# Second group's first layers in runs of four, the first group's last sums copied earlier, and the last half finished in two parts

## The diff under test

The second group's back pairs run in another order: two of them stand together behind layers 4 to 7 and behind layer 13, and the ring has six slots instead of four. The first group's copy of its last sums moves from the last step to n = 18, one step of X0 earlier. The second group's last half is copied, turned, added and stored in two parts of two chunks, the turns in banks 5 and 6; each part's store is one DMA for both sequences instead of one for each sequence of the half.

```diff
@@ -62,7 +62,7 @@
 RS_BITS, RS_A, RS_B, RS_C, RS_D = 1595601536.0, -2.42901563461125, 1.2658638376298397, 1.3383844523617254, 1.1492265884538582
 MASK_ROWS = 32
 BIAS_AT, MASK_AT = D, D + MASK_ROWS
-HB = 4
+HB = 6
 VK = 2 * (2 * D + PH)
 
 
@@ -309,13 +309,16 @@
             sp.dma_start(ffn_sb[:, :], ffn).then_inc(ffn_in, 16)
             sp.wait_ge(S["dist_masked"], 2 * B)
             sp.dma_start(rest_in, mrows).then_inc(ffn_in, 16)
-            for g in range(NG):
-                for k in range(2):
-                    sp.wait_ge(S["y_set"], 2 * g + k + 1)
-                    for f in range(NH_):
-                        sp.dma_start(out[2 * g + f, 2 * k * P:(2 * k + 2) * P].rearrange("(c p) d -> p c d", p=P),
-                                     h[:, g, 2 * k:2 * k + 2, f]).then_inc(stored, 16)
-            sp.wait_ge(stored, 2 * 16 * B)
+            for g, k in ((0, 0), (0, 1), (1, 0)):
+                sp.wait_ge(S["y_set"], 2 * g + k + 1)
+                for f in range(NH_):
+                    sp.dma_start(out[2 * g + f, 2 * k * P:(2 * k + 2) * P].rearrange("(c p) d -> p c d", p=P),
+                                 h[:, g, 2 * k:2 * k + 2, f]).then_inc(stored, 16)
+            for n in range(2):
+                c = 2 + n
+                sp.wait_ge(S["y_set"], 4 + n)
+                sp.dma_start(out[2:4, c * P:(c + 1) * P].rearrange("f p d -> p f d"), h[:, 1, c]).then_inc(stored, 16)
+            sp.wait_ge(stored, 16 * (6 + 2))
 
         @block.gpsimd
         def _(pool):
@@ -546,7 +549,11 @@
                     act.wait_ge(S["y_mm"], 8 * g + 4 * k + 4)
                     if g:
                         act.wait_ge(S["yt_mm"], k + 1)
-                    nc.scalar.copy(y_t[:, k], bank[2][:, :]).then_inc(S["y_copied"], 1)
+                    if g and k:
+                        for n in range(2):
+                            nc.scalar.copy(y_t[:, k, 2 * P * n:2 * P * (n + 1)], bank[2][:, 2 * P * n:2 * P * (n + 1)]).then_inc(S["y_copied"], 1)
+                    else:
+                        nc.scalar.copy(y_t[:, k], bank[2][:, :]).then_inc(S["y_copied"], 1)
 
                 for n in range(19):
                     if n == 10:
@@ -557,8 +564,11 @@
                         if at >= HB:
                             act.wait_ge(S["y_mm"], (at - HB) // 2 + 1)
                         nc.scalar.activation(hid[:, at % HB], bank[hid_bank[at % 3]][:, :], ACT.Gelu).then_inc(S["hid_set"], 1)
+                    if n == 18 and g == 0:
+                        copy_y(1)
                     yield
-                copy_y(1)
+                if g:
+                    copy_y(1)
                 yield
 
             follow({"T": token, "P": project, "Q": queries, "C": chunks, "W": weights, "X": experts})
@@ -941,17 +951,31 @@
                         mm = nc.tensor.transpose(bank[turn_bank[g] + k][:, c * P:(c + 1) * P], y_t[:, k, c * P:(c + 1) * P], ident)
                     mm.then_inc(S["yt_mm"], 1)
 
+                def last_turn():
+                    pe.wait_ge(S["y_set"], 2)
+                    for n in range(2):
+                        pe.wait_ge(S["y_copied"], 4 + n)
+                        for c in (2 * n, 2 * n + 1):
+                            mm = nc.tensor.transpose(bank[5 + n][:, c * P:(c + 1) * P], y_t[:, 1, c * P:(c + 1) * P], ident)
+                        mm.then_inc(S["yt_mm"], 1)
+
+                if g:
+                    backs = {3: (0,), 7: (2, 4), 9: (6,), 13: (8, 10), 15: (12, 14)}
+                else:
+                    backs = {n: (n - 3,) for n in range(3, 19, 2)}
                 for n in range(19):
                     if n < 16:
                         hidden(n)
-                    if n >= 3 and n % 2:
-                        back(n - 3)
+                    for first in backs.get(n, ()):
+                        back(first)
                     if g and n == 12:
                         turn(0)
                     yield
                 if g == 0:
                     turn(0)
-                turn(1)
+                    turn(1)
+                else:
+                    last_turn()
                 yield
 
             follow({"T": token, "P": project, "Q": queries, "C": chunks, "W": weights, "X": experts})
@@ -1342,10 +1366,10 @@
                 yield
                 yield
 
-                def output(k):
-                    dve.wait_ge(S["yt_mm"], 2 * g + k + 1)
-                    yt = bank[turn_bank[g] + k][:, :].rearrange("p (c j d) -> p j c d", j=2, d=D)
-                    tiles = slice(4 * k, 4 * k + 4)
+                def output(k, at, count, tiles):
+                    dve.wait_ge(S["yt_mm"], count)
+                    cols = slice((tiles.start - 4 * k) * P, (tiles.stop - 4 * k) * P)
+                    yt = bank[at][:, cols].rearrange("p (c j d) -> p j c d", j=2, d=D)
                     dve.wait_ge(S["y_base"], g + 1)
                     link(nc.vector.tensor_tensor(v8(h[:, g])[:, tiles], yt[:, 1], v8(h[:, g])[:, tiles], ALU.add))
                     nc.vector.tensor_tensor(v8(h[:, g])[:, tiles], yt[:, 0], v8(h[:, g])[:, tiles],
@@ -1357,11 +1381,14 @@
                         dve.wait_ge(S["hx_set"], g + 1)
                         nc.vector.tensor_tensor(v8(h[:, g]), v8(h3[:, g]), bc(tok_mean[:, g], D), ALU.add).then_inc(S["y_base"], 1)
                     if g and n == 12:
-                        output(0)
+                        output(0, 4, 3, slice(0, 4))
                     yield
                 if g == 0:
-                    output(0)
-                output(1)
+                    output(0, 6, 1, slice(0, 4))
+                    output(1, 7, 2, slice(4, 8))
+                else:
+                    output(1, 5, 4, slice(4, 6))
+                    output(1, 6, 5, slice(6, 8))
                 yield
 
             follow({"T": token, "P": project, "Q": queries, "C": chunks, "W": weights, "X": experts})
```

## The computation

```python
h = tok(x, mask, rel_dist, ...)               # neighbours, MLP, layer norm
h = h + attn(layernorm(h), ...)               # holographic attention
h = h + ffn(layernorm(h), ...)

def ffn(x, Wg, bg, W1, b1, W2, b2):           # E = 8 experts, H = 128, K = 2
    gate_scores = x @ Wg + bg
    _, idx = jax.lax.top_k(gate_scores, K)
    mask = jax.nn.one_hot(idx, E, dtype=x.dtype).sum(axis=-2)
    xf = x.reshape(-1, Dv); mf = mask.reshape(-1, E)
    h = jax.nn.gelu(jnp.einsum('td,edh->teh', xf, W1) + b1[None], approximate=False)
    y = jnp.einsum('teh,ehd->ted', h, W2) + b2[None]
    return jnp.einsum('ted,te->td', y, mf).reshape(x.shape)
```

## Baseline

| | |
|---|---|
| time, median of 3 runs | 175.92 us |
| the profiled execution's own time | 175.03 us |
| its span | 173.3 us |
| tensor engine busy (PE) | 145.1 us, 84% |
| vector engine busy (DVE) | 121.9 us, 70% |
| scalar engine busy (ACT) | 76.5 us, 44% |
| chain that ended last, share by engine | PE 60%, DVE 29%, ACT 5%, issue 4% |

### Its profile

How to read it: one execution, slowest core, us unless ns; L and a number is a source line. 1 busy time by engine, 2 the same in 40 slices (tenths; PEclk the granted TensorE clock), 3 DMA queues, 4 the chain that set the end, 5 groups by cost and what they waited for, 6 DMA issues and landing times.

```text
span 173.3 us, 2294 instructions
## 1 busy us (share of the span) xinstructions
PE 145.1 (84%) x781; PEld 85.8 (49%) x781; DVE 121.9 (70%) x348; ACT 76.5 (44%) x126; POOL 15.1 (9%) x41
## 2 busy tenths in 40 slices
PE   5799999999923974999768968469999999699981
PEld 2273744547922224668657435146558535344520
DVE  6999999794898989998898999973226494050101
ACT  2010351666582509647913222427252734825540
POOL 5404000740001600000000000000000000000000
PEclk9956999999975567559999999999999999999999
DMA  4999923000000000000000000000000000002011
GB/s 122 349 424 430 419 114 109 12 0 0 0 0 4 0 0 0 0 4 0 0 4 0 0 0 4 2 0 0 0 4 0 0 0 0 0 19 45 0 30 30
DMA packets 3778, 9.21 MB, mean 53 GB/s; under 512 B 2356, under 2 KB 2484, under 8 KB 3256
## 3 DMA queue, kind: packets, MB, share of 16 engines
q1 hardware_dynamic: 3768, 9.08, 14.0%
HBM read 8.55 MB, written 0.52 MB: 52 GB/s over the span
## 4 chain that ended last, share of the span: by engine, by line
PE 60%; DVE 29%; ACT 5%; issue 4%; POOL 0%; DVEq 0%; ACTq 0%; POOLq 0%
PE bank L930 9%; PE bank L914 6%; PE bank L628 5%; PE bank L915 4%; PE bank L606 3%; PE bank L691 3%; DVE invpos L991 2%; PE bank L779 2%; PE bank L706 2%; PE bank L619 2%; PE bank L703 2%; PE bank L699 2%; PE bank L708 1%; DVE q_sc L1223 1%; DVE proj L1110 1%
## 5 line engine op out<-in xcount | busy, mean ns | idle before, releaser
L559 ACT ACTIVATE hid<-bank 128x512 f32<-128x512 f32 x32 | 17.9, 599 | 21.4 <-PE bank L915 21.3
L572 PE MATMUL bank<-spin 128*128 128x512 bf16 x67 | 17.9, 406 | 6.1 <-POOL spin L324 2.0
L1350 DVE TENSOR_TENSOR h<-bank,h 128x256 f32<-128x256 f32 x4 | 1.7, 423 | 21.7 <-PE bank L941 21.7
L930 PE MATMUL bank<-hid,ffn_sb 128*64 128x512 f32 x64 | 16.8, 614 | 0.0
L914 PE MATMUL bank<-xp,w1hi 128*128 128x512 f32 x32 | 14.7, 458 | 0.4 <-ACT xp L543 0.4
L572 PEld LDWEIGHTS bank<-spin 128*128 128x128 bf16 x67 | 6.5, 106 | 14.3 <-DVE hc L1312 2.3
L915 PE MATMUL bank<-xp,w1lo 128*128 128x512 f32 x32 | 12.7, 395 | 0.0
L1248 DVE TENSOR_TENSOR dist_sb<-bank,fold_sb 128x256 f32<-128x256 f32 x16 | 6.0, 419 | 7.8 <-PE bank L784 6.9
L914 PEld LDWEIGHTS bank<-xp,w1hi 128*128 128x128 f32 x32 | 6.0, 188 | 8.6 <-ACT hid L559 4.4
L1032 DVE TENSOR_TENSOR dist_sb<-dist_sb,mask_in 128x1024 f32<-128x1024 f32 x8 | 9.2, 1211 | 0.0
L628 PE MATMUL bank<-dist_sb,neigh 128*64 128x512 f32 x32 | 9.1, 678 | 0.0
(11 more groups left out here) (266 smaller groups left out, 333.9 us busy)
## 6 DMA issues: line engine op xcount, KB each, us to landing
dist_sb<-in_dist SPq DMA_DIRECT2D x4, 1024.0 KB, 11.3
mask_in<-in_mask SPq DMA_DIRECT2D x2, 512.0 KB, 8.1
fold_sb<-in_folded SPq DMA_DIRECT2D x1, 998.0 KB, 11.0
ffn_sb<-in_ffn SPq DMA_DIRECT2D x1, 816.0 KB, 17.8
late_sb<-in_late SPq DMA_DIRECT2D x1, 728.5 KB, 16.3
mask_in<-in_mrows SPq DMA_DIRECT2D x1, 512.0 KB, 3.2
out<-h SPq DMA_DIRECT2D x8, 64.0 KB, 1.7
early_sb<-in_early SPq DMA_DIRECT2D x1, 167.0 KB, 2.3
```

The source lines that it names most:

```text
L559: nc.scalar.activation(hid[:, at % HB], bank[hid_bank[at % 3]][:, :], ACT.Gelu).then_inc(S["hid_set"], 1)
L572: nc.tensor.matmul(bank[i][:, :], spin[:, 0:P], spin[:, :], start=True, stop=True)
L930: mm = nc.tensor.matmul(bank[2][j * D:(j + 1) * D, :], K["e_w2"][:, (e + j) * D:(e + j + 1) * D], hid[:, (at + j) % HB], start=False, stop ...
```

## On the chip

The edit saved 1.5% of the run time.

The changed kernel took 173.19 us (median of 4 runs, 173.12 to 173.3) against 175.95 us for the kernel before (175.77 to 176.03): ratio 0.9845, 95% interval 0.9828 to 0.9862, that is 2.76 us less. The profiled execution took 173.25 us and its span is 171.5 us.

A forecast was written before the change was run, and what follows sets the result against it. From 148 us to the end the kernel was taken as one chain on the tensor engine at full clock. Gains of 1.44 + 0.66 + 0.1 + 0.4 = 2.6 us, less 0.1 for slips, gave 173.4 us, range 172.8 to 174.1.

The forecast's parts named there:

- The waited copy: Before the second group's first back pair: copying ahead of the xp casts saves 1.37 us, plus 0.07 us for no cold start.
- The runs of four: Second group's back pairs and layers: two new merges, each saving 0.20 + 0.13 us, together 0.66 us.
- The ring of six: Activations in the second group's runs of four: six slots free in time, so no new stall was expected.
- three banks: Second group's layers: with three banks layer 7 needs only the activation of layer 4, so no new stall was expected.
- Copy, turn and sums in two parts: From the last back pair to the last sum's end: 2.1 us in halves instead of 2.23, a gain of 0.1.
- One store behind the last sum: End of the kernel: one store issue instead of two after the last sum, a gain of 0.4 us.
- Slower by a lower clock: Denser tensor engine loses its granted clock: two slices at half clock cost 4.3 us, about 177.7 us; slower given 0.03.
- The 0.1 us taken off for slips: Whole change: 0.1 us taken off the summed gain of 2.6 us for small slips.

The follow-up runs named there:

- the runs alone: The kernel before with only the ring of six and the new order of the back pairs: 175.12 us against 175.71 us, ratio 0.9973.
- the end alone: The kernel before with only the last half's copy, turn, sums and stores in two parts: 174.84 us against 175.71 us, ratio 0.9950.
- the copy alone: The kernel before with only the earlier copy of the first group's last sums: 173.83 us against 175.71 us, ratio 0.9902.

## Afterwards

### Why the prediction held in direction and total, and where two of its terms were off

The main cause of the measured 2.76 us (ratio 0.9845, interval 0.9828 to 0.9862) is a wait of the tensor engine that is gone. Before the change its first back pair of the second group needed bank 2, and bank 2 was free only when the scalar engine had copied the first group's last sums out of it. That copy stood in the scalar engine's queue behind four activations, though its input had been ready for 4.1 us. With this copy alone moved forward, the stretch between the two groups' back pairs fell from 5.30 to 3.99 us and the stretches behind it kept their length (16.41 us as before, 2.24 against 2.23, 2.61 against 2.55): 1.31 of the 2.64 us that the traces account for. The other 0.12 us of the medians' difference lies within the spread of the runs (0.26 us before, 0.18 after).

**The waited copy, forecast at 1.44 us: right in mechanism, 0.13 us too large.** The forecast had it fit into an idle time of the scalar engine ahead of the casts for the second group, and the layers behind the casts not delayed. That is what came: the copy took 0.59 us and the first cast began 0.6 us after the last back pair, before and after. The step that missed is where the tensor engine becomes free. The forecast let the bias matmul (32 rows of the array) start at 150.24 us, 0.24 us behind the start of the fourth layer's last matmul, as the matmuls of a series do. But that matmul is recorded with 0.40 us, to 150.40 (the first row, from before), and in the changed kernel the bias matmul began 0.32 us behind the start of the same matmul and ended 0.81 us behind it (the other two):

```profile
150.00 0.40 PE L915 MATMUL bank<-xp,w1lo 128*128 128x512 f32 x1
```

```profile
150.83 0.39 PE L925 MATMUL bank<-xp,w1lo 128*128 128x512 f32 x1
...
151.15 0.49 PE L936 MATMUL bank<-xp,eb 32*128 32x512 f32 x1
```

From 150.00 that gives a back pair at 150.81 instead of 152.11, 1.30 us. A step behind a pipelined series, of another shape, is counted from the end of the last matmul and not by the spacing within the series.

**The runs of four, forecast at 0.66 us: right.** The back pairs and layers of the second group fell from 16.41 to 15.73 us, and with the runs alone, to 15.74. Each merge takes out one change from the 128x64 back pairs to the 128x128 layers (a first layer matmul took 0.43 us behind a back pair, 0.23 us otherwise), and one start of a back pair (two alone 2.02 us, adjacent 1.87 to 1.89). The same two durations hold in every run here. A layer that follows a turn, also 128x128, took 0.23 to 0.24 us. The Trainium skill, page "TensorEngine Tiling (Array Packing)", section Key Properties, says that changing the tiling mode drains the tensor engine. By that rule fewer changes of shape are what is saved, and the trace agrees with 0.20 us at each change from back pair to layer; that the engine drains is the page's word, while the trace shows only when the weight load comes: for the layer behind a back pair it began 0.08 us before the back pair's end (157.35 and 157.43 in the changed kernel), for the next one together with the matmul ahead of it (157.70).

**The ring of six: credited, but not needed.** The forecast had said that the ring frees its slots in time. It does, but so does a ring of four: with it the activations wait 1.42 and 2.27 us for slots, and the stretch takes 15.76 against 15.73 us. The other condition that the forecast named, three banks, held with four slots too: layer 7 needs only the activation of layer 4, and the tensor engine was through with layer 7 at 155.13 us, before the activation of layer 6 began at 156.24.

**Copy, turn and sums in two parts, forecast at 0.1 us: right.** They took 2.12 us after 2.23. Halving pays so little since a half costs more than half: a copy of 256 columns took 0.38 us against 0.59 for 512, a sum of 128 columns 0.29 against 0.42 for 256. The Trainium skill, page "ScalarE: Activation LUTs", section "Step-by-step: what each stage is for", has 0.833 ns for each element of a lane whatever the function; the two copies here differ by 0.21 us for 256 elements, 0.82 ns each, and leave about 0.17 us that doesn't shrink.

**One store behind the last sum, forecast at 0.4 us: right for what it counted, but the stretch lost 0.54.** From the last sum to the end of the span were 2.55 us before and 2.01 after. The forecast counted the issue that is gone: the last issue began 0.45 us behind the last sum before and 0.03 us after, 0.42 us less. It put at nothing what comes from there to the end of the span, and that fell too, from 2.10 to 1.98 us, with the span given to 0.1 us: the last issue lasted 0.47 us before and 0.37 after, and its landing was 1.7 and 1.6 us behind its begin. With the last part's store put back into two issues of 32 KB each, the last one began 0.43 us behind the last sum, and the stretch was 2.33 us. So a second issue costs 0.4 us. Why the last issue and its landing were 0.1 us shorter was not shown. That 64 KB instead of 128 wait behind the last sum may have a part in it; but in the changed kernel the first part's 64 KB had been issued only 0.52 us ahead of the last, against 0.42 us before, so the first part's data had hardly more time to leave.

**Slower by a lower clock, given a small chance:** it didn't happen. The granted clock stayed at its full level, 2.4 GHz (9 in every slice of the page), from the first group's last back pairs to the end, before and after.

The two misses, 0.13 us too much and 0.14 too little, have nothing to do with each other and cancel by luck, and so the sum of 2.6 us stands beside 2.64 us in the traces. The 0.1 us taken off for slips wasn't needed: 173.4 us was forecast and 173.19 us measured.

### What to carry to other kernels

Where one engine's copy frees a buffer for another engine, look at what stands ahead of it in its queue and when its input was ready: here the input was ready 4.1 us before the copy ran, there was an idle time long enough in between, and moving one instruction gave half of the gain. Group matmuls of one array shape together, when the buffers between them allow it, and count the changes of shape: bringing two back pairs together gave 0.33 us each time. At the end of a program, one store issue behind the last arithmetic is better than two: a second one put the last issue 0.4 us later. Splitting the arithmetic itself gave 0.11 us.

### What the runs showed of the hardware that was not expected

**The same kernel has two lengths ahead of this stage, and the shorter one shows the lower mean clock.** The kernel before took 174.63 to 176.15 us in 23 runs on one chip. Its 8 runs with a mean granted clock of 0.88 to 0.89 have a median of 174.87 us, its 14 runs with 0.93 one of 175.80 us. The row of the granted clock over 40 slices, of the kernel with the runs alone (174.23 us, 0.88) and of the one with the end alone (174.84 us, 0.931):

```profile
PEclk9957999999965555569998589999999999999999
```

```profile
PEclk9999999999985558589999699999999999999999
```

In the first the clock also falls early, in slices 3 and 4, and is low for longer in the middle; yet its first group's back pairs end at 146.65 us against 147.26 in the second. The mean clock alone doesn't set this length: in the run of the changed kernel with a ring of four slots (0.88) they end at 147.21 us. Why the early fall goes with a shorter run was not tried. Both have the full clock in the whole stretch that the change touches. Compared within one level of the clock, the pieces agree with the traces: the copy alone gave 1.16 us (3 runs at 0.88 to 0.89) or 1.38 (one at 0.93), the runs alone 0.67 (10 runs at 0.925 to 0.931), the end alone 0.52 (5 runs at 0.93) or 0.70 (4 runs at 0.88 to 0.89). A median over a mixture of both levels moves with the mixture, by up to 0.9 us. The three stretches from the first group's last back pair to the last sum repeated within 0.03 us in all traces that share that part of the code; the one up to the end of the span, which is given to 0.1 us only, within 0.06 us.

**A small store's landing hardly depends on its size:** 1.5 us for 32 KB and 1.6 to 1.7 us for 64 KB, counted from the begin of the issue. An issue that followed right behind another lasted longer: 0.37 and then 0.47 us before, 0.36 and then 0.43 with two issues of 32 KB, but 0.37 both times in the changed kernel, where 0.15 us lie between them. The Trainium skill, page "DMA: Bandwidth & Descriptors", section "Anatomy of one DMA — SWDGE (gpsimd) path", has a fixed cost of about 2.0 us for a transfer of another path (issued by GpSimd), most of it the receipt from the memory written; here the whole landing was 1.6 us for 64 KB on the sync engine's queue, and that it is mostly fixed agrees.
